# Single early FFN operations placed inside the last steps of attention and of the mixer

## The edit

The FFN's step functions keep their order of operations, but most operations go through `once`, which runs one for each tile a single time. A second function, `early`, is called at named places inside the steps of attention (layer 0) and of the mixer (layer 1), and takes single FFN operations out of their later steps. The whole FFN steps then all follow the end of attention or of the mixer. Where the first FFN ends, `between` runs single mixer operations inside FFN steps in the same manner. Which operation stands where is written out by engine:

```diff
# GpSimd
+            def early(s, place):          # layer 1
+                    if (s, place) == (9, 2):
+                        once(rstd, 0)
+                    if (s, place) == (9, 5):
+                        once(shift, 0)
+                    if (s, place) == (9, 10):
+                        once(rstd, 1)
+                    if (s, place) == (10, 6):
+                        once(shift, 1)
+                    if (s, place) == (11, 10):
+                        once(scale, -4)
+                    if (s, place) == (12, 3):
+                        once(divide, -4)
+                        once(rstd, 2)
+                        once(shift, 2)
+                        once(scale, -3)
+                    if (s, place) == (12, 4):
+                        once(divide, -3)
+                        once(scale_back, -4)
+                        once(rstd, 3)
+                        once(shift, 3)
+                        once(scale, -2)
+                        once(divide, -2)
+                        once(scale_back, -3)
+                        once(rstd, 4)
+                        once(shift, 4)
+                    if (s, place) == (12, 9):
+                        once(scale, -1)
+                        once(divide, -1)
+                        once(scale_back, -2)
+                    if (s, place) == (13, 4):
+                        once(rstd, 5)
...
+                        once(scale, 1)
-                if s in (36, 37, 38, 39, 40, 41, 42):
-                    ffn(s - 36)
...
+            for s in range(NCH + 6):
                 first_column(s - 3)
-                shift(s - 2)
+                once(shift, s - 2)
                 ratio(s - 5, 0)
+                early(s, 2)
                 ratio(s - 5, 1)
+                early(s, 3)
                 residual(s - 6, 1)
+                early(s, 4)
                 weigh_value(s - 4, 1)
+                early(s, 5)
                 mix_value(s - 3, 1)
+                early(s, 6)
                 mix_value(s - 3, 0)
-                rstd(s - 1)
+                once(rstd, s - 1)
                 residual(s - 6, 0)
+                early(s, 9)
                 weigh_value(s - 4, 0)
-            mixer_at = (35, 36, 37, 40)
-            for s in range(7, NT + 11):
-                ffn(s)
-                for k, at in enumerate(mixer_at):
-                    if s == at:
-                        mix_step(k)
-            ffn = ffn_pool(pool, 1)
-            ffn_at = (10, 10, 10, 11, 12, 12)
...
+            for s in range(NT + 11):
                 ffn(s)
# ScalarE
+            def early(s, place):
+                if layer == 0:            # (37, 12) normalise 0; (39, 9) normalise 1; (40, 8) magnitude -4
...
+                else:
+                    if (s, place) == (10, 15):
+                        once(normalise, 0)
+                    if (s, place) == (11, 5):
+                        once(normalise, 1)
+                    if (s, place) == (12, 8):
+                        once(magnitude, -4)
+                        once(normalise, 2)
+                        once(magnitude, -3)
+                        once(normalise, 3)
+                        once(high, -4)
+                        once(magnitude, -2)
+                    if (s, place) == (13, 5):
+                        once(normalise, 4)
-            ffn_at = (11, 11, 11, 12, 12, 13)
# TensorE
+            def early(s, place):          # layer 0 alone
+                    if (s, place) == (40, 8):
+                        once(turn, -4)
-                if s in (36, 37, 38, 39, 40, 41, 42):
-                    ffn(s - 36)
-            ffn_at = (13, 13, 13, 13, 13)
# VectorE
+            def early(s, place):
+                if layer == 0:
+                    if (s, place) == (35, 3):
+                        once(stats, 0)
...
+                    if (s, place) == (39, 8):
+                        once(inverse, -4)
...
+                    if (s, place) == (40, 3):
+                        once(away, -4)
+                        once(inverse, -3)
+                    if (s, place) == (40, 7):
+                        once(back, -4)
+                        once(stats, 3)
+                        once(mean, 3)
...
+                    if (s, place) == (41, 3):
+                        once(low, -4)
+                else:
+                    if (s, place) == (8, 5):
+                        once(stats, 0)
+                        once(mean, 0)
+                    if (s, place) == (8, 11):
+                        once(stats, 1)
+                    if (s, place) == (9, 12):
+                        once(mean, 1)
+                    if (s, place) == (11, 1):
+                        once(maxima, -4)
-                if s in (36, 37, 38, 39, 40, 41, 42):
-                    ffn(s - 36)
...
-            mixer_at = (33, 35, 36, 40)
...
-            ffn_at = (8, 9, 11, 12, 12)
```

More of the change, by code:

```diff
@@ L418, in scale_back, with once @@
                                    per_block(f_s[g % 2][:, b], b.stop - b.start), ALU.mult).then_inc(F["z"], 1)
-            def step(s):
-                scale_back(s - 9)
-                rstd(s - 2)
-                shift(s - 2)
-                scale(s - 7)
-                divide(s - 7)
-            return step
+            done = set()
+            def once(operation, *which):
+                if (operation, which) not in done:
+                    done.add((operation, which))
+                    operation(*which)
@@ new lines, in step @@
+            def step(s, between=lambda s, place: None):
+                once(scale_back, s - 9)
+                once(rstd, s - 2)
+                once(shift, s - 2)
+                once(scale, s - 7)
+                once(divide, s - 7)
+                between(s, 4)
+            def early(s, place):
+                if layer == 0:
+                    pass
+                else:
[30 more added lines that the diff above has]
+                        once(rstd, 5)
+                        once(shift, 5)
+                        once(scale, 0)
+                        once(divide, 0)
+                        once(scale_back, -1)
+                        once(rstd, 6)
+                        once(shift, 6)
+                        once(scale, 1)
@@ L428, in _ @@
+            return step, early
         @block.gpsimd
@@ L820, in _ @@
                 probs_out(s - 9, 1)
+                early(s, 12)
                 x_hi(s - 5)
@@ L902, in copy_out, with once, between @@
                                ACT.Copy).then_inc(MH["oc"][h], 1)
-            def mix_step(s):
-                last_column(s - 4, 1)
+            done = set()
+            def once(operation, *which):
+                if (operation, which) not in done:
+                    done.add((operation, which))
+                    operation(*which)
+            def between(s, place):
+                if (s, place) == (38, 3):
+                    once(normalise, 0, 0)
+                    once(normalise, 0, 1)
+                    once(old, 0, 0, 1)
+                    once(old, 0, 0, 0)
+                    once(old, 0, 2, 1)
+                    once(last_column, 0, 0)
+                    once(old, 0, 2, 0)
@@ L922, in mix_step @@
+                once(old, s - 3, 2, 1)
                 copy_value(s - 4, 1)
[L923 to L933, removed]
-            ffn_at = (11, 11, 11, 12, 12, 13)
[L935 to L939, removed]
@@ L940, in _ @@
-            for s in range(len(ffn_at), NT + 11):
+                once(last_column, s - 3, 0)
+                once(old, s - 3, 2, 0)
+            for s in range(NT + 11):
                 ffn(s)
@@ L1010, in down, with once, step @@
                 pe.matmul(bank[7][:, 0:D], hi[:, LAST, :], dnT[0][:, IC - 1, :], start=False, stop=True).then_inc(F["dn"], 1)
-            def step(s):
-                turn(s - 8)
+            done = set()
+            def once(operation, *which):
+                if (operation, which) not in done:
+                    done.add((operation, which))
+                    operation(*which)
+            def step(s, between=lambda s, place: None):
+                once(turn, s - 8)
                 gate_up(s - 5, "B")
@@ L1260, in project_out, with once, between @@
                 m.then_inc(MH["o"][h], 1)
-            def mix_step(s):
+            done = set()
+            def once(operation, *which):
+                if (operation, which) not in done:
+                    done.add((operation, which))
+                    operation(*which)
+            def between(s, place):
+                if (s, place) == (38, 4):
+                    once(turn, 0, 1)
+                    once(turn, 0, 0)
+            for s in range(NT + 11):
+                ffn(s, between)
+            ffn, early = ffn_pe(pe, 1)
+            for s in range(NCH + 6):
                 project_out(s - 6, 1)
@@ L1395, in residual, with once, step @@
```

(42 more changed lines are left out.)

155 lines of the change are left out of this document (100 added, 55 removed).

## The computation

```python
x = x + attn_a(_layernorm(x))     # 16 heads, each query sees a window of 64 keys, then @ Wo.T
x = x + ffn(_layernorm(x))
x = x + attn_b(_layernorm(x))     # the "mixer": k, v, r from x and the previous row, a scan over time
x = x + ffn(_layernorm(x))        # same weights as the first FFN

def fp4_quant_dequant(x):         # blocks of 16 along the last dim
    scale = jnp.maximum(jnp.max(jnp.abs(xb), axis=-1, keepdims=True) / 6.0, 1e-12)
    idx = jnp.searchsorted(_MID, jnp.abs(xb / scale))
    return (_GRID[idx] * jnp.sign(xb / scale) * scale).reshape(shape)

def ffn(x):                       # 256 -> 704 -> 256
    gate, y = fp4_linear(x, w_gate), fp4_linear(x, w_up)     # fp4_linear quantises both sides
    return fp4_linear(jax.nn.silu(gate) * y, w_down)

def mixer_core(k, v, r):          # per channel, over 512 rows
    den = den * td + exp(k); num = num * td + exp(k) * v
    return (sigmoid(r) * num / (den + 1e-8)) @ Wo.T
```

## The kernel as it stood

| what | value |
|---|---|
| time, median of 3 | 984.32 us (983.68 to 985.57) |
| the profiled execution's own time | 984.82 us |
| its span | 983.0 us |
| its mean granted TensorE clock | 0.964 of full speed |
| PE busy | 897.8 us, 91% |
| DVE busy | 823.9 us, 84% |
| POOL busy | 556.6 us, 57% |
| ACT busy | 540.8 us, 55% |
| chain that ended last, PE's share | 74% |

### One profiled run, no edit

One profiled execution on the slowest core, in us unless ns is written; L12 is line 12 of the kernel. 1 busy time (PEld: TensorE's weight loads), 2 busy tenths in 40 slices (PEclk: granted clock), 3 DMA queues, 4 the chain that ended last, 5 costly groups with the idle time before them and its releaser, 6 DMA issues.

```text
span 983.0 us, 21543 instructions
## 1 busy us (share of the span) xinstructions
PE 897.8 (91%) x7942; PEld 735.2 (75%) x7942; DVE 823.9 (84%) x1402; ACT 540.8 (55%) x900; POOL 556.6 (57%) x755
## 2 busy tenths in 40 slices
PE   3799999999999777999999968999967799999998
PEld 2678888878888666989889865445536698988887
DVE  5578787877777749999999867999994999999986
ACT  2477777766766644444444447677833445444432
POOL 4435654522120247777777543578777777777753
PEclk8799999999999989999999998999987999999999
DMA  9100000000000000000000000000000000000001
GB/s 292 59 2 2 2 2 3 2 2 2 2 3 2 2 1 1 1 1 1 1 1 1 1 1 1 0 1 0 1 0 1 6 17 22 18 21 22 17 23 33
DMA packets 14630, 14.16 MB, mean 14 GB/s; under 512 B 2498, under 2 KB 14272, under 8 KB 14528
## 3 DMA queue, kind: packets, MB, share of 16 engines
q1 hardware_dynamic: 14528, 12.79, 4.2%
HBM read 8.59 MB, written 4.19 MB: 13 GB/s over the span
## 4 chain that ended last, share of the span: by engine, by line
PE 74%; DVE 9%; POOL 6%; issue 5%; ACT 4%; DMA 1%; DVEq 0%; SPq 0%; ACTq 0%; POOLq 0%
PE psum L258 16%; PE psum L260 14%; PE psum L259 14%; PE psum L1167 6%; PE psum L1244 6%; PE psum L966 5%; PE psum L1149 4%; PE psum L1128 3%; PE psum L1112 2%; POOL f_y L409 1%; POOL f_q L417 1%; DVE a_VB L1481 1%; ACT m_old L857 1%; PE psum L1179 1%; PE psum L1026 1%
## 5 line engine op out<-in xcount | busy, mean ns | idle before, releaser
L258 PE MATMUL psum<-guT_hi,f_hi 128*128 128x512 f32 (+1 forms) x384 | 156.3, 407 | 16.4 <-DVE f_lo L1311 13.5
L409 POOL TENSOR_TENSOR f_y<-f_in,f_inv 128x960 f32<-128x960 f32 (+2 forms) x72 | 118.5, 1645 | 57.7 <-DVE f_inv L1351 57.7
L260 PE MATMUL psum<-guT_hi,f_lo 128*128 128x512 f32 (+1 forms) x384 | 145.7, 379 | 0.0
L259 PE MATMUL psum<-guT_lo,f_hi 128*128 128x512 f32 (+1 forms) x384 | 145.6, 379 | 0.0
L417 POOL TENSOR_TENSOR f_q<-f_q,f_s 128x960 f32<-128x960 f32 (+2 forms) x72 | 118.5, 1646 | 5.0 <-DVE f_q L1367 5.0
L696 ACT ACTIVATE f_hi<-psum 128x1024 fp32r<-128x1024 f32 x56 | 57.5, 1026 | 89.0 <-PE psum L966 89.0
L674 ACT ACTIVATE f_in<-xres,f_small 128x256 f32<-128x256 f32 x64 | 38.5, 601 | 121.3 <-POOL f_small L393 121.3
L258 PEld LDWEIGHTS psum<-guT_hi,f_hi 128*128 128x128 f32 x384 | 73.0, 190 | 38.1 <-DVE f_lo L1311 21.0
L1487 DVE TENSOR_REDUCE a_max<-psum 128x4 f32<-128x512 f32 x128 | 84.6, 683 | 17.9 <-PE psum L1128 17.9
L786 ACT ACTIVATE a_E<-a_E 128x512 f32<-128x512 f32 x128 | 76.9, 627 | 37.0 <-DVE a_E L1496 36.5
L258 PE MATMUL psum<-dnT_hi,f_hi 128*128 128x256 f32 x320 | 92.1, 288 | 3.8 <-DVE xres L1395 3.8
(11 more groups left out here) (212 smaller groups left out, 2617.6 us busy)
## 6 DMA issues: line engine op xcount, KB each, us to landing
xres<-in_L_attn_a_x_dram SPq DMA_DIRECT2D x8, 512.0 KB, 6.1
out_dram<-xres SPq DMA_DIRECT2D x32, 128.0 KB, 1.7
dn_nat<-in_L_ffn_w_down_dram SPq DMA_DIRECT2D x1, 704.0 KB, 9.7
gu_nat<-in_L_ffn_w_gate_dram SPq DMA_DIRECT2D x1, 640.0 KB, 7.1
gu_nat<-in_L_ffn_w_up_dram SPq DMA_DIRECT2D x1, 640.0 KB, 8.1
aq_nat<-in_L_attn_a_Wq_dram SPq DMA_DIRECT2D x1, 256.0 KB, 3.8
ak_nat<-in_L_attn_a_Wk_dram SPq DMA_DIRECT2D x1, 256.0 KB, 4.4
av_nat<-in_L_attn_a_Wv_dram SPq DMA_DIRECT2D x1, 256.0 KB, 4.7
```

The lines of the kernel that those rows point to most:

```text
L258: pe.matmul(dst, lhs[0], rhs[0], start=first, stop=False)
L259: pe.matmul(dst, lhs[0], rhs[1], start=False, stop=False)
L260: return pe.matmul(dst, lhs[1], rhs[0], start=False, stop=last)
L409: pool.tensor_tensor(blocks(f_y[g % 2][:, c]), blocks(f_in[g % 2][:, c]), per_block(f_inv[:, b], b.stop - b.start), ALU.mult).then_inc(F[" ...
```

## A guess before measuring

The prediction placed the cost where stages drain and fill, with steady FFN stages unchanged and TensorE full: 3.5 us from mixer to second FFN plus 2.5 us from attention to first FFN, 984.3 - 6 = 978.3 us, range 974 to 983.5.

## On the chip

New time over old: 0.9875, so faster.

The kernel with the change takes 972.63 us (median of 4 executions, 970.86 to 975.38); the kernel before took 984.95 us beside it (4 executions, 983.68 to 987.14). The ratio is 0.9875, with a 95% interval of 0.9844 to 0.9906: 12.3 us faster, where 6 us were forecast. The range began at 974 us and did not hold the median. The profiled execution of after was the longest of its four (975.38 us, span 973.6 us, granted clock 0.974); the others had 0.974 to 0.988.

A forecast was written before the change was run, and what follows sets the result against it.

The forecast's parts named there:

- The step that failed: Attention to first FFN: last projection ahead of gate_up(0) fills TensorE's wait, 1.5 us; VectorE's wait returns about 1 us; sum 2.5 us.
- The second half of the same step: Attention's last tiles: VectorE waits 1.42 us for GpSimd's scale; with the reciprocal placed later about 1 us comes back.
- The mixer's end, 3.5 us forecast: Mixer to second FFN: earlier last numerator scans and an earlier scaling of tile -3 together give 3.5 us.
- The first term: Mixer's end: last numerator scans move up by about 2.3 us; the multiply, the projection and everything behind follow.
- The second was mis-sized: Mixer's end: GpSimd's two closing residuals, 2.52 us, now stand behind the scaling of tile -3; 1 to 1.5 us expected.
- the projection's low clock: Mixer's end: after idling 10.17 us, TensorE runs its last projection at a low clock, 0.59 granted; 16 matmuls take 6.56 us.
- The ramp behind each seam: FFN's start behind each seam, two wide GpSimd operations per tile: as long as before, so the gains should survive it.
- The rival that came about and cost nothing: Mixer's tail: GpSimd's early FFN operations delay residual, last copy out, gate_up(0)'s last third some 5 us; 987 us; slower-outcome chance 0.06.

## Afterwards

### Why the prediction was right about the direction and too small by half

The forecast was 6 us, to 978.3 us (974 to 983.5); measured were 12.3 us, to 972.63 us.

**The main cause.** The kernel is faster because attention's last tile and the mixer's last chunk no longer stand behind FFN work that waits; each end gives about half. With the changed placement at attention's end alone the kernel took 976.85 us against 983.17 (6.3 us, ratio 0.9945, 0.9926 to 0.9964), with that at the mixer's end alone 978.43 (4.7 us, 0.9957, 0.9933 to 0.998), and both took 971.76 on the same chip (11.4 us). The forecast had 2.5 us and 3.5 us. That the placement gains is shown at both ends. Its size is firm at the mixer's end; at attention's end it varies with TensorE's clock.

**The step that failed: attention's end as the sum of two separate waits, 1.5 + 1 us.** The prediction said that attention's last projection, put ahead of gate_up(0), the first wide matmuls of the FFN, would fill a wait of 2.45 us that TensorE had for f_lo (the low part of their input). It priced that at 1.5 us, about the projection's own length. That is TensorE's view of it. The path runs through what the projection releases: attention's last residual, its statistics on VectorE, rstd and shift on GpSimd, normalise on ScalarE, where ScalarE stood idle for 6.05 us in the kernel before, a table load of 1.28 us, and then the FFN's first silu. In the first trace of the changed kernel the last residual is 6.2 us earlier (349.77 against 355.95) and the silu 5.3 us (354.69 against 360.01). With gate_up(0) put back ahead of the projection in the changed kernel, gate_up(0) began sooner (345.72 against 349.53 us) and the kernel was still slower, 975.96 us against 971.76. A part of these 4.2 us is not the order's: that execution also took 1.8 us or more longer in stretches behind attention's end, which the edit leaves as they were.

**The second half of the same step: VectorE's wait, "about 1 us".** The wait of 1.42 us for GpSimd was taken as a cost by itself. Moved alone in the kernel before, it gave nothing (983.6 against 983.18 us), as ScalarE's first magnitude (the absolute values of the first filling tile), waiting 1.71 us for VectorE's last score subtraction, held the exponential of attention's last tile at the same place. With that magnitude moved too, attention's residual of tile 30 came 1.6 us sooner behind that of tile 28, and the medians were 982.64 against 984.82 us (2.2 us); but the FFN's first product (the multiply of its two halves) came no sooner in that trace, so that this price stays open. TensorE's new order alone, in the kernel before, gave 1.3 us (981.88 against 983.18), which is what the prediction had priced. Its projection then waited 2.68 us for the low part of attention's last output. VectorE has that 3.35 us behind the output itself in this kernel, with a whole FFN step in between, and 1.44 us behind it in the changed one. So the pieces are in a chain: VectorE's waits alone 0, TensorE's order alone 1.3 us, all together 6.3 us. A forecast that adds one wait and one length came out low. How the 6.3 us divide isn't settled.

**The clock at attention's end, which the prediction left out.** TensorE was granted 0.66, 0.70 and 0.62 of its clock in the three stretches of 5 us from 340 to 355 us in one execution of the changed kernel, and 1.00 in all three in another; the first product of the first FFN then came 3.4 us sooner (297.0 against 300.4 us behind attention's first residual). The Trainium skill, "TensorE: Matmul & The Clock Gate", section "Wait — 56ns, not 53.3ns?", has 512-column matmuls starting 426.7 ns apart at 1.2 GHz and 215.7 ns apart at 2.4 GHz. The trace agrees with the first figure and is some 0.02 us above the second: the first matmuls of gate_up(0) start 0.43 us apart in the first of the two executions and 0.23 in the second. The Trainium skill, same page, section "What's actually happening", calls the number of slow matmuls at a kernel's start variable from run to run; these two executions of one program differ in the same way in the middle of it. Four traces have the whole change at attention's end. In them that first product comes 297.0 (twice), 300.4 and 302.4 us behind the first residual, the last of these at a clock of 0.50, 0.50 and 0.61 in the three stretches; in the kernel before it was 305.4 us, at 0.50, 0.84 and 0.50. So the same placement is ahead by 2.9 us in the slowest of the four, near the 2.5 us forecast, and by 8.4 us at the full clock. The clock is thus a likely second reason, beside the chain, why 2.5 us were too few; how much of the 6.3 us is its share stays open. The full clock in all three stretches was seen in 2 of these 4 traces and in none of the others, the two that have the change there in part among them. Whether the change makes it likelier stays open; four traces cannot show that.

**The mixer's end, 3.5 us forecast, 4.7 measured.** The cause was right: VectorE's last numerator scans stood behind a reduction and a reciprocal of the FFN. The first term was right in size too: from the start of the last long reciprocal to the scans it is 3.2 us, 5.5 before, so 2.3 as forecast, and TensorE's wait ahead of the last projection shrank from 10.17 to 7.45 us. The second was mis-sized: that two closing residuals of GpSimd, 2.52 us long, no longer stand ahead of the scaling of tile -3 (the second of the FFN's four filling tiles) was priced at 1 to 1.5 us, with no row that showed other work to hide the rest, and from the scans to the second FFN's first product 2.5 us were gained. Put back alone, the old order (three residuals of 3.74 us in all ahead of that scaling) delayed the product by 2.4 us (23.6 us behind the last long reciprocal instead of 21.2), and TensorE waited 2.20 us for the scaled tile. The clock isn't the cause here: with the old placement it is 26.0 us at a granted clock of 0.67 as well as at 0.80. The prediction named the projection's low clock and put no price on it; its 16 matmuls took 6.56 us before and 5.79 after.

**What held.** Nothing was expected where the first FFN ends, and from the first product of the first FFN to the first mix it is 236.0 us in both first traces. Over all traces that distance is 234.3 to 237.0 us, so a gain or loss of 1 us there would not be seen. The ramp behind each seam was expected to be as long as before and to keep the gains: from the second FFN's first product to its last it is 210.3 us before and 210.7 after.

**The rival that came about and cost nothing.** GpSimd's small FFN operations ahead of the mixer's residuals were said to bring the residual, the last copy out and the last third of gate_up(0) some 5 us later than forecast, for 987 us. (Five more than 978.3 are 983.3, so the 987 doesn't follow.) The residual did come later: the last of the mixer ends at 754.2 us (752.90 + 1.31), at 750.2 before (747.66 + 2.52), and counted from the last long reciprocal it is 9.1 us later. But nothing on the path waits for it. The last copy out starts 1.0 us later by that count (18.2 against 17.3 us), the last third of gate_up(0) 5.3 us sooner (18.9 against 24.2), and the second FFN's first product, at 745.11 us, is over before that residual begins. GpSimd had room for the early operations: of the 10 us that begin 6.1 us behind the start of that reciprocal it is busy for 8.93, before for 8.23.

**The distance from 9.4 to 12.3 us.** The two first traces differ by 983.0 - 973.6 = 9.4 us, of which attention's end has 5.0 and the mixer's 4.8, less 0.4. The medians differ by 12.3, since the profiled execution of after was the slowest of four; the second trace of the same kernel has a span of 968.4 us.

### What to carry to other kernels

Where a stage drains into the next on in-order engines, don't price a moved operation by its own length or by the wait on its engine: follow what it releases across the engines to the next stage's first full-width operation, and look at the others on that path that stand behind foreign work as well. Such placements can be in a chain. One at a time they may give nothing (VectorE's waits alone gave 0 here), so move the whole set before judging it, and keep all engines in the same manner: whole steps on VectorE beside single operations on the other engines made a new wait of 8.12 us, and attention's end became 4.8 us longer than before the change. A drained stretch is also where the clock differs from one execution to the next, so compare several traces before giving a price to a piece. Sort each engine's closing operations so that nothing that waits for another engine stands ahead of the old stage's last step.

### What the runs showed of the hardware that was not expected

- One and the same program differs by more than the pieces measured here. The kernel with attention's end alone took 974.04 us at a mean granted clock of 0.986 and 982.18 us at 0.960; the kernel before lay between 980.73 us (0.981) and 987.6 us (0.967). Terms of 1 to 3 us needed 12 executions each, or distances between events within the traces.
- At attention's end the same instructions took 5.4 us more or less from one trace to another: the first FFN's first product came 297.0 us behind attention's first residual with a granted clock of 1.00 from 340 to 355 us, and 302.4 us behind it with 0.50, 0.50 and 0.61.
- At attention's end the granted clock was 0.50 in all of 340 to 355 us in the kernel before with VectorE's and ScalarE's waits moved, and the first product then came 305.3 us behind the first residual, the same as before (305.4, at 0.50, 0.84 and 0.50), though the residual of tile 30 was 1.6 us sooner behind that of tile 28. The gain ahead of the drained stretch was lost in it, with the clock as the likely reason, which is not shown.
- The table load between attention's exponential and the first silu took 1.28 us. The Trainium skill, "ScalarE: Activation LUTs", section "What ACT_TABLE_LOAD costs", gives about 1283 ns for it, which the trace agrees with, and a drain of about 1380 ns with it. In the second execution of the changed kernel ScalarE's last operation before the load ended at 350.69 us and the silu began at 352.00, 1.31 us in all, so no such drain is seen there.
